# First layer of an attention kernel: stages of the next batch, stores and the output product in other ticks, one split on DVE

### What is the reference?

```python
# x: (8, 128, 512); weight: (8, 512, 512); 32 heads of 16, 8 key/value heads
h = einsum('bsi,boi->bso', x, weight[adapter_ids])      # "cond"
q, k, v = h @ wq, h @ wk, h @ wv
attn = softmax(q k^T / 4, causal)                       # per batch and head
x = x + (attn @ v).reshape(b, s, 512) @ wo              # "wo1" and the residual
x = x + ffn(second_attention(x))                        # second layer, 8 key/value groups x 8 batches
```

### What was edited?

The stages of the batches to come are placed in other ticks: the conditioning product, h transposed, k and v, q, and their transposes are made some ticks sooner (k of batch b+2 is transposed and split in ticks 6 and 7 of batch b, where it was made a batch later in ticks 0 and 1). The product of k and v writes the other half of the PSUM pair (b1 for b0). The k rows are stored at s = 0 and loaded back at s = 1, the q rows are both stored and both loaded at s = 2. x1's transpose, its store, the normalisation and the split ahead of the output product move to other values of s, and the waits on bank b2 follow that order. The masks, angles and tables on POOL start three to four ticks sooner. Ahead of the ticks, the second tile is split on DVE where POOL did it, its loads come sooner, and the first half of batch 2's conditioning product stands ahead of the first scores. The tick list is two ticks longer.

```diff
@@ -205,8 +205,8 @@
             return slice(P * b, P * (b + 1))
 
         STEP_LAG = 2
-        TICKS = STEPS + 11
-        FACTORS_AT = (1, 3, 5)
+        TICKS = STEPS + 13
+        FACTORS_AT = (3, 5, 7)
 
         EVICTED_BY_ACT = (1, 5, 6)
 
@@ -400,18 +400,19 @@
             load_x_t(0)
             load_lora_weight(0)
             load_weights1()
+            load_x_t(1)
+            load_lora_weight(1)
             load_lora_factor(0)
             load_gate()
-            load_x_t(1)
-            load_lora_weight(1)
-            e.dma_start(wo_raw[:, :, :], I["w_o1"]).then_inc(ev("ld_wo"), 16)
             load_lora_factor(1)
             store_kT(0)
+            e.dma_start(wo_raw[:, :, :], I["w_o1"]).then_inc(ev("ld_wo"), 16)
             load_kT(0)
             for part in range(2):
                 store_qT(0, part)
+            load_x_t(2)
+            for part in range(2):
                 load_qT(0, part)
-            load_x_t(2)
             load_lora_weight(2)
             e.dma_start(page_ids[:, :], I["page_ids"]).then_inc(ev("ld_pages"), 16)
             e.dma_start(lens_i[:, :], I["lens"].partition_broadcast(P)).then_inc(ev("ld_small"), 16)
@@ -420,31 +421,36 @@
             e.dma_start(kw[:, :], I["k_norm_w"].partition_broadcast(P)).then_inc(ev("ld_small"), 16)
             load_x(0)
             load_x(1)
-            store_lora_factor(0)
             load_lora_factor(2)
             for n in range(TICKS):
                 b, s = divmod(n, 8)
-                if s == 1 and 0 <= b - 2 < B:
-                    store_x1(b - 2)
-                if s == 1 and b + 3 < B:
-                    load_x_t(b + 3)
-                    load_lora_weight(b + 3)
+                if s == 0 and b + 1 < B:
+                    store_kT(b + 1)
+                if n == 0:
+                    load_x_t(3)
+                    load_lora_weight(3)
+                    store_lora_factor(0)
+                if s == 1 and b + 1 < B:
+                    load_kT(b + 1)
                 if s == 2 and b + 1 < B:
-                    store_kT(b + 1)
-                    load_kT(b + 1)
-                if s == 3 and b + 1 < B:
                     for part in range(2):
                         store_qT(b + 1, part)
+                    for part in range(2):
                         load_qT(b + 1, part)
+                if s == 3 and 0 <= b - 2 < B:
+                    store_x1(b - 2)
                 if s == 3 and 2 <= b < B:
                     load_x(b)
+                if s == 5 and b + 4 < B:
+                    load_x_t(b + 4)
+                    load_lora_weight(b + 4)
                 if n in FACTORS_AT:
                     m = 1 + FACTORS_AT.index(n)
                     store_lora_factor(m)
                     if m == 1:
                         load_lora_factor(3)
-                if s == 4 and 3 <= b < 7:
-                    store_table(b - 3)
+                if s == 7 and 2 <= b < 6:
+                    store_table(b - 2)
                 k = n - (8 * (B - 2) + 2)
                 if 0 <= k < 2 * C:
                     load_weight(0, k // 2, k % 2)
@@ -623,25 +629,23 @@
                 e.tensor_tensor(a_l[:, r, :, :], a_eff[:, r, :, :], f32(a_h[:, r, :, :]), ALU.subtract)\
                     .then_inc(ev("po_al"), 1)
             constants()
-            split_lora_weight(1)
             split_wo1()
             split_lora_weight(2)
             for n in range(TICKS):
                 b, s = divmod(n, 8)
-                if s == 4:
-                    if 0 <= b - 1 < B:
-                        oT_low(b - 1)
-                    if b + 3 < B:
-                        split_lora_weight(b + 3)
+                if s == 1 and b + 3 < B:
+                    split_lora_weight(b + 3)
+                if s == 3 and 0 <= b - 1 < B:
+                    oT_low(b - 1)
                 if s == 0:
                     if 0 <= b - 1 < B:
                         inverse_rows(b - 1)
-                    if b == 1:
-                        masks()
-                    if b == 2:
-                        angles()
-                    if 3 <= b < 7:
-                        table(b - 3)
+                if n == 5:
+                    masks()
+                if n == 13:
+                    angles()
+                if s == 4 and 2 <= b < 6:
+                    table(b - 2)
                 k = n - (8 * (B - 2) + 2) - 2
                 if 0 <= k < 2 * C:
                     split_weight(0, k // 2, k % 2)
@@ -713,6 +717,15 @@
                 e.tensor_copy(lw_h[:, :, :], lw_raw[:, :, :]).then_inc(ev("dv_lw"), 1)
                 x_high(b)
 
+            def second_split():
+                cols = token_cols(1)
+                lora_weight_high(1)
+                e.wait_ge(ev("dv_xh"), 2)
+                e.tensor_tensor(xT_l[:, :, cols], xr[:, :, :], f32(xT_h[:, :, cols]), ALU.subtract)\
+                    .then_inc(ev("x_split"), 1)
+                e.tensor_tensor(lw_l[:, :, :], lw_raw[:, :, :], f32(lw_h[:, :, :]), ALU.subtract)\
+                    .then_inc(ev("lw_split"), 1)
+
             def lora_factor(m):
                 since(e, "st_leff", 32 * m)
                 e.wait_ge(ev("pe_leff"), m + 1)
@@ -911,30 +924,31 @@
             first_split()
             weights1_low()
             hT_low(0)
+            kT_low(0)
+            second_split()
+            qT_low(0)
             lora_factor(0)
-            kT_low(0)
-            lora_weight_high(1)
-            qT_low(0)
             hT_low(1)
+            kT_low(1)
             lora_weight_high(2)
             max1(0)
             for n in range(TICKS):
                 b, s = divmod(n, 8)
                 if s == 0 and 0 <= b - 2 < B:
                     residual1(b - 2)
-                if s == 1 and b + 1 < B:
-                    kT_low(b + 1)
-                if s == 2:
+                if s == 1:
                     if b + 1 < B:
                         qT_low(b + 1)
-                    if 0 <= b - 2 < B:
-                        x1T_low(b - 2)
-                if s == 3 and 0 <= b - 1 < B:
+                    if b + 3 < B:
+                        lora_weight_high(b + 3)
+                if s == 2 and 0 <= b - 1 < B:
                     o1_norm(b - 1)
-                if s == 4 and b + 3 < B:
-                    lora_weight_high(b + 3)
-                if s == 5 and b + 2 < B:
+                if s == 4 and 0 <= b - 2 < B:
+                    x1T_low(b - 2)
+                if s == 3 and b + 2 < B:
                     hT_low(b + 2)
+                if s == 7 and b + 2 < B:
+                    kT_low(b + 2)
                 if n + 1 < STEPS:
                     max1(n + 1)
                 if 0 <= n - STEP_LAG < STEPS and (n - STEP_LAG) % 8 not in EVICTED_BY_ACT:
@@ -1033,7 +1047,7 @@
                 e.activation(flat(hT_h[:, :, :]), b1, ACT.Copy).then_inc(ev("ac_hT"), 1)
 
             def kv1_out(b):
-                k, v = b0[:, 0:KV1 * HD1], b0[:, KV1 * HD1:2 * KV1 * HD1]
+                k, v = b1[:, 0:KV1 * HD1], b1[:, KV1 * HD1:2 * KV1 * HD1]
                 e.wait_ge(ev("pe_kv1"), b + 1)
                 since(e, "pe_kT", b)
                 e.activation(k_sb[:, :], k, ACT.Copy).then_inc(ev("ac_kv1"), 1)
@@ -1175,32 +1189,35 @@
             h1(1)
             hT_high(1)
             kv1_out(1)
+            q1_out(1)
+            kT_high(1)
             for n in range(TICKS):
                 b, s = divmod(n, 8)
-                if s == 1 and b + 1 < B:
-                    q1_out(b + 1)
-                    kT_high(b + 1)
-                if s == 2:
+                if s == 1:
+                    if b + 2 < B:
+                        h1(b + 2)
                     if b + 1 < B:
                         qT_high(b + 1)
-                    if 0 <= b - 2 < B:
-                        x1T_high(b - 2)
-                if s == 3 and 0 <= b - 1 < B:
+                if s == 2 and 0 <= b - 1 < B:
                     invT_out(b - 1)
-                if s == 4:
-                    if b + 2 < B:
-                        h1(b + 2)
+                if s == 4 and 0 <= b - 2 < B:
+                    x1T_high(b - 2)
+                if s == 3:
                     if 0 <= b - 1 < B:
                         oT_high(b - 1)
+                    if b + 2 < B:
+                        hT_high(b + 2)
                 if s == 5 and b + 2 < B:
-                    hT_high(b + 2)
+                    kv1_out(b + 2)
                 if s == 6 and b + 2 < B:
-                    kv1_out(b + 2)
+                    q1_out(b + 2)
+                if s == 7 and b + 2 < B:
+                    kT_high(b + 2)
                 if n < STEPS:
                     exp1(n)
                 if 0 <= n - STEP_LAG < STEPS and (n - STEP_LAG) % 8 in EVICTED_BY_ACT:
                     pT1_out(n - STEP_LAG)
-                if n == 22:
+                if n == 18:
                     sines()
                 if n == STEPS + 4:
                     squares(0)
```

(56 more changed lines are left out.)

### What did one profiled run look like?

The page is one execution under the profiler, slowest core; times in us unless marked ns, Lnnn a source line. Parts: engine busy times, 40 slices in busy tenths (PEclk is TensorE's granted clock), DMA queues, the critical chain, the costliest instruction groups (busy, mean ns, idle before and its releaser), DMA issues.

```text
span 1462.6 us, 29667 instructions
## 1 busy us (share of the span) xinstructions
PE 1362.3 (93%) x8080; PEld 1159.9 (79%) x8080; DVE 1000.9 (68%) x2845; ACT 799.4 (55%) x2453; POOL 902.0 (62%) x1364
## 2 busy tenths in 40 slices
PE   4667876699999999999999999999999999999999
PEld 3446664588888888888888888888888888888877
DVE  4345745477777777777777777777777777778842
ACT  2447765455555555555555555555555555555531
POOL 3466413367767666777677666766776677667720
PEclk9879997899999999999999999999999999999999
DMA  6644545122222222221222222222222222232113
GB/s 201 181 110 139 145 114 139 53 76 76 68 62 67 69 62 61 66 81 44 77 59 71 63 65 67 66 60 63 66 62 66 65 76 61 61 71 60 36 41 101
DMA packets 103015, 116.00 MB, mean 79 GB/s; under 512 B 26683, under 2 KB 73148, under 8 KB 101828
## 3 DMA queue, kind: packets, MB, share of 16 engines
q1 hardware_dynamic: 102852, 114.11, 28.7%
HBM read 101.44 MB, written 12.58 MB: 78 GB/s over the span
## 4 chain that ended last, share of the span: by engine, by line
PE 74%; POOL 8%; DMA 5%; DVE 4%; issue 4%; SPq 2%; ACT 2%; POOLq 0%; DVEq 0%; ACTq 0%
PE bank L1464 5%; PE pair L1439 5%; PE pair L1440 5%; PE pair L1441 5%; PE bank L1451 5%; PE bank L1466 4%; PE bank L1465 4%; PE bank L1388 4%; PE bank L1389 4%; PE bank L1387 4%; PE pair L1251 3%; PE pair L1253 3%; PE pair L1252 3%; PE bank L1253 2%; PE pair L1451 2%
## 5 line engine op out<-in xcount | busy, mean ns | idle before, releaser
L612 POOL TENSOR_TENSOR prob<-prob,inv 128x640 f32<-128x640 f32 x256 | 315.4, 1254 | 67.6 <-DVE inv L862 60.2
L1131 ACT ACTIVATE prob<-prob,nm 128x640 f32<-128x640 f32 x256 | 212.8, 831 | 174.2 <-DVE nm L853 174.2
L853 DVE CUSTOM_DVE_ANT_0 prob<-pair,key_mask,q_nscale 128x640 f32<-128x640 f32 x256 | 225.4, 883 | 37.7 <-PE pair L1441 34.8
L1138 ACT ACTIVATE PT_h<-bank 128x512 fp32r<-128x512 f32 x214 | 125.4, 597 | 123.7 <-PE bank L1451 123.7
L1439 PE MATMUL pair<-KT_h,QT_h 128*128 128x320 f32 x512 | 159.6, 312 | 1.4 <-DVE xT_l L776 1.4
L1440 PE MATMUL pair<-KT_l,QT_h 128*128 128x320 f32 x512 | 159.1, 311 | 0.0
L1441 PE MATMUL pair<-KT_h,QT_l 128*128 128x320 f32 x512 | 158.9, 310 | 0.0
L867 DVE TENSOR_TENSOR PT_l<-bank,PT_h 128x512 fp32r<-128x512 f32 x214 | 143.3, 684 | 2.3 <-ACT PT_h L1138 1.8
L787 DVE TENSOR_TENSOR VN_l<-bank,VN_h 128x128 fp32r<-128x128 f32 x64 | 18.7, 292 | 173.6 <-ACT VN_h L1110 173.6
L1464 PE MATMUL bank<-PT_h,V_h 128*128 128x512 f32 x256 | 124.2, 485 | 4.3 <-DVE PT_l L867 2.8
L1451 PE MATMUL bank<-ident,prob 128*128 128x128 f32 x856 | 124.7, 272 | 0.0
(11 more groups left out here) (211 smaller groups left out, 3955.8 us busy)
## 6 DMA issues: line engine op xcount, KB each, us to landing
kv<-in_kv_cache SPq DMA_DIRECT2D x1024, 32.0 KB, 1.7
tabs<-tabs_dram SPq DMA_DIRECT2D x64, 256.0 KB, 3.5
wst<-in_w_qkv SPq DMA_DIRECT2D x32, 384.0 KB, 3.5
wost<-in_w_o SPq DMA_DIRECT2D x32, 256.0 KB, 3.1
lw_raw<-in_lora_w SPq DMA_DIRECT2D x7, 1024.0 KB, 5.5
qst<-qk_dram SPq DMA_DIRECT2D x48, 128.0 KB, 3.5
xr<-in_x_t SPq DMA_DIRECT2D x8, 256.0 KB, 3.4
qk_dram<-qkT_h SPq DMA_DIRECT2D x8, 256.0 KB, 2.1
```

The source lines that it names most:

```text
L612: e.tensor_tensor(prob[:, h, :], prob[:, h, :], inv2[:, h:h + 1].broadcast_to([P, KEYS]), ALU.mult)\
L853: e.tensor_tensor_reduce(out=prob[:, h, :].rearrange("p (a k) -> p a k", a=2), in0=pair[h % 2][:, :, 0:KEYS // 2], in1=key_mask[:, b, :].r ...
L1131: e.activation(prob[:, h, :], prob[:, h, :], ACT.Exp, bias=nm2[:, h:h + 1], scale=-1.0, accum_out=sum2[:, h:h + 1]).then_inc(ev("ac_exp2"), 1)
```

### How fast was the old version?

| what | before |
|---|---|
| median of 3 runs | 1466.09 us (1464.32 to 1469.26) |
| the profiled execution, its own time | 1464.43 us |
| its span | 1462.6 us |
| mean granted TensorE clock | 0.972 |
| PE / DVE / ACT / POOL busy | 93% / 68% / 55% / 62% of the span |

### What was predicted before the run?

The prediction took the first 290 us, where PE idles on others, as what counts; 15 + 10 + 4 - 6 = 23 us off 1466 us gave 1443 us, range 1428 to 1459 us.

### Did it help?

Run time went down by 2.5%.

| what | before | after |
|---|---|---|
| median | 1467.46 us (4 runs, 1464.32 to 1469.26) | 1430.41 us (4 runs, 1429.95 to 1430.87) |
| ratio | | 0.975, 95% interval 0.973 to 0.9769 |
| profiled execution, its own time | 1464.43 us | 1429.95 us |
| its span | 1462.6 us | 1428.1 us |
| mean granted TensorE clock | 0.972 | 0.982 |

A forecast was written before the change was run, and what follows sets the result against it.

The forecast's parts named there:

- The loop through DRAM: First layer, PE's 17.5 us of waits for rows back from DRAM: k and q stored sooner take off 15 us.
- The estimate of 10 us for q's stores and loads: Between two batches: q needs one store and one load, with the issues between them an estimated 10 us.
- The side work on POOL: First layer, PE's 19.0 us of waits for the output's low half: earlier masks and one more tick take off 10 us.
- Shorter hops: Shorter hops between banks: a few us more gained, entered as 4 us in the sum.
- 6 us given back: Masks ahead of first inverse rows, first scores behind a piece of batch 2, and heavy ticks: 6 us lost.
- the heavy ticks: Ticks with the output product beside conditioning, said to stay; part of the 6 us lost.
- The floor of 22 us a batch: PE busy 17.70 and ACT 15.85 of 20 us: a batch of 25 us can't fall much below 22 us.
- The other side: One-bank chain from residual to output product, delayed by POOL's masks: 1 us lost per batch, about 1474 us; slower 0.07.

### Why was the prediction right, with terms that were mis-sized?

The forecast was 1443 us, 1428 to 1459 us; the kernel went from 1467.46 to 1430.41 us, 2.5% faster, inside the range and near its low end. The gain was 37 us where 23 had been summed, so it is the width of the range, 31 us, that took it in: of the terms of the sum two were far off.

**Main cause.** The new places of the stages and the early side work on POOL pay in full only together. The new places make k, q and the next batches' tokens sooner: PE waited 17.5 us for rows loaded from DRAM before and not at all in any of the four kernels with the new places, and batch 0 takes 19.3 to 20.0 us in these, where it takes 30.7 to 34.8 us in the four with the old ones. But the new places also put the split of a conditioning weight behind 17 us of masks in POOL's queue, ahead of the low half of the output that PE wants; with the masks, angles and tables in their old ticks, batches 1 and 2 take 77 to 79 us for 60 us before, and the gain is lost (1465.94 us with q's transfers in series and the second tile's split on POOL, as much as before). With the side work early too, PE's waits for that low half fall from 19.0 to 1.7 us: the kernel takes 1441.72 us with q in series, 24 us less than before, and 1430.41 us with q's transfers grouped. In the old order of stages, grouping the q transfers brought 15.2 us, the early masks and tables 6.2 us, and both 20.0 us. The rest, 16 us between 1446.39 and 1430.41 us, is what the new places of the stages add when both parts are there. Which of the new places brings it was not run apart, nor was the second tile's split on DVE.

**The loop through DRAM, put at 15 of its 17.5 us.** That PE would stop waiting for the loaded rows was right: all 17.5 us went. I had put it down to k's early store and q's single round together. The places of k and q do it by themselves: with them and q still stored and loaded in series, no such wait is left. Grouping q alone, in the old order, gave 15.2 us and left 9.9 us of waits; that this is so near to 15 is luck, as the sum meant both parts. In the new order putting q back in series cost 11.3 us, not by this wait but by what stands behind it in SyncE's queue: the weight of batch 2 is issued 4.8 us later, and the first weight of the second layer 8.8 us later, where the batch it falls in had begun only 3.7 us later. The estimate of 10 us for q's stores and loads was near: they take 9.0 us for batch 4 after, and took 12.2 us before. The loop then has some 8 us to spare in that batch. The Trainium skill ("DMA: Bandwidth & Descriptors", section "Anatomy of one DMA") puts some 2.0 us of every transfer down to setup and completion whatever its size, for transfers issued from GpSimd. The rows here, with SyncE issuing, are shorter: 64 KB of k took 1.62 us to be stored (the store at 25.34 us after), and the 256 KB of q's high half 2.1 us (the median after). Four times the bytes cost 0.5 us more, so by an estimate from these two most of such a store is a fixed part, and putting two in flight at once is what shortens the chain.

**The side work on POOL, put at 10 of its 19.0 us.** I had expected the masks' earlier start and one tick more ahead of the output product to take 10 us off PE's waits for the low half. The waits fell by 17.3 us, but the early masks brought only 6.2 us in the old order, since the loop took over: with them alone PE waited 26.2 us for loaded rows instead of 17.5. In the new order their place is worth 29.7 us; there the split of the conditioning weight (5.8 us) also stands ahead of the low half, and PE's longest wait for it is 12.4 us for 7.1 us before. The prediction read one wait's size as the price of the part that removes it; it was 4 us too much for the old order and 20 us too little for the new one.

**Shorter hops, put at 4 us, and 6 us given back.** I had given 4 us for shorter hops between banks and taken 6 us back for the masks ahead of the inverse rows, the later first scores and the heavy ticks. That is a net loss of 2 us for the new places of the stages, where they bring 16 us on top of the other two parts. This step failed in sign. The forecast did not look at batch 0 by itself. Its eight steps took 34.2 us before and 19.5 us after. Before, k of batch 1 was stored only at 60 us, and PE waited 6.0 us for that batch's q rows; after, k is stored at 42.38 us, ahead of batch 0's first scores (SyncE's issue before, PE's wait between 57 and 84 us before, the issue after):

```profile
60.12 0.45 SPq L303 DMA_DIRECT2D qk_dram<-qkT_h  x1
```

```profile
PE bank L1327 <- DMA qst<-qk_dram: 6.0, 1, 6.0
```

```profile
42.38 0.33 SPq L303 DMA_DIRECT2D qk_dram<-qkT_h  x1
```

The 6.0 us are less than half of batch 0's 14.7 us; how the rest divides among the new places stays open. The first scores do start later, as forecast, 5.4 us in this pair of traces (in the four kernels with the old places alone it spreads over 4.8 us). The inverse rows do wait behind the masks, 5.7 us in batch 1, as forecast. Both are paid for by batch 0.

**The floor of 22 us a batch.** From PE and ACT, busy for 17.70 and 15.85 of 20 us in the middle, I had put a floor of some 22 us under a batch. Batches 3 to 6 take 24.1, 24.1, 21.9 and 21.6 us, so it looks kept, but batch 0, which has no output product of an earlier batch beside it, takes 19.5 us. Nor is it busy engines that hold batch 6: PE is busy for 14.42 and ACT for 16.32 of its 21.6 us. Batch 6 had taken 30.1 us before, so there was more room than an average of the middle shows.

**The other side**, a loss of 1 us a batch to 1474 us because residual, inverse rows, x1's transpose and output product follow one another through one PSUM bank with a tick each, did not come: PE waited 0.7 us for x1's transposed low half ahead of the output product.

### What carries over to other kernels?

When a tiled kernel waits on two side chains in turn, the wait that a part removes is not its price: the other chain may take it over (here 8.7 of 11.1 us), or the part may be what makes another one pay. So measure it alone on the kernel before and alone taken out of the kernel after (here 6.2 and 29.7 us for the same early side work). Put long work with distant readers, like 17 us of masks, where its engine idles and ahead of what the busy engine asks for, and look at each batch by itself: batches 0 and 6 gave 14.7 and 8.5 us, the five between them 9.1 us together. Count everything that shares a DMA issuing queue; storing and loading two halves in series held up the next weight by 4.8 us.

### What did the runs show of the hardware?

- The same split (128 x 2048, low half from raw and high half) takes 4.6 us on POOL and 2.28 us on DVE (both in the trace of after). The Trainium skill ("GPSIMD Engine Reference", section 3.1, "Elementwise — side-by-side cycle accounting") gives 4497 and 2293 ns for a two-input addition of 2048 columns; the trace agrees.
- TensorE was granted half its clock (1.2 of 2.4 GHz) in a stretch where it was busy throughout, just after an idle stretch of 8.4 us. After, 50 to 54 us and then 60 to 64 us:

```profile
50.00:54.00 4.00, 4.00 (x15) 3.42 (x14) 0.95 (x9) 0.00 (x0) 0.00 (x0) 0.50 0.78 221
60.00:64.00 4.00, 2.88 (x16) 1.67 (x17) 3.18 (x21) 3.46 (x16) 4.00 (x1) 1.00 0.93 161
```

  In the timeline after, matmuls of the conditioning product with 512 columns start 0.43 us apart at the first level (at 51.11, 51.53 and 51.96 us) and 0.23 us apart at the second (at 55.66 and 55.89 us). The Trainium skill ("TensorE: Matmul & The Clock Gate", Part 1) names the same two levels, and starts of such matmuls 426.7 and 215.7 ns apart; the trace agrees within 0.02 us. So a wait can cost more than its length. Of the 34.5 us between the profiled executions 13.2 us are shorter busy time of PE for the same matmuls; how much of the gain is clock was not measured apart.
- The low half of q, a store of 256 KB, landed in 2.3 to 2.7 us (medians of the four kernels where it is in flight together with the high half's store), and in 4.1 to 4.3 us in the four where it is issued beside the loads of the high half. The loads are the longer ones there: q's 128 KB loads took 4.2 to 4.3 us in the first four and 3.4 to 3.5 us in the others.
